# Perceiver-style layer on one core: order of the tail's stages, and which engine makes P's low halves

**Profiler page.** One profiled execution on the slowest core, in us unless ns is written; L12 is line 12 of the kernel. 1 busy time (PEld: TensorE's weight loads), 2 busy tenths in 40 slices (PEclk: granted clock), 3 DMA queues, 4 the chain that ended last, 5 costly groups with the idle time before them and its releaser, 6 DMA issues.

```text
span 1598.8 us, 23716 instructions
## 1 busy us (share of the span) xinstructions
PE 1505.9 (94%) x7342; PEld 693.4 (43%) x7342; DVE 882.1 (55%) x1872; ACT 594.9 (37%) x1129; POOL 162.8 (10%) x258
## 2 busy tenths in 40 slices
PE   8999999999999999999989999999999896776877
PEld 4444444444444444444444444444444343453422
DVE  2477877777426545555533556666555626585312
ACT  2745444444213444433221234444323113584211
POOL 0111111111000000000000000000000203474000
PEclk9999999999999999999999999999999998998688
DMA  8366666655352333311123233333212120001000
GB/s 303 88 184 181 191 179 169 157 147 133 107 123 76 105 105 95 102 59 52 46 66 92 67 105 101 102 99 105 85 47 84 46 67 1 1 9 21 0 0 27
DMA packets 150319, 149.12 MB, mean 93 GB/s; under 512 B 87680, under 2 KB 87936, under 8 KB 150272
## 3 DMA queue, kind: packets, MB, share of 16 engines
q1 hardware_dynamic: 150000, 147.46, 31.8%
q0 software_dynamic: 272, 1.05, 0.2%
HBM read 105.48 MB, written 25.17 MB: 82 GB/s over the span
## 4 chain that ended last, share of the span: by engine, by line
PE 87%; DVE 8%; ACT 2%; issue 1%; DMA 0%; POOL 0%; DVEq 0%; SPq 0%; POOLq 0%; ACTq 0%
PE banks L1351 86%; DVE aw L1231 1%; DVE junk L1237 1%; PE banks L1575 1%; DVE diag L1009 1%; DVE pn L1342 0%; DVE ea L1039 0%; ACT h L825 0%; ACT qu L598 0%; ACT pn L862 0%; PE banks L1354 0%; DVE st L904 0%; DVE junk L1238 0%; DMA pn<-in_wk 0%; DVE hs L877 0%
## 5 line engine op out<-in xcount | busy, mean ns | idle before, releaser
L1351 PE MATMUL banks<-ah,pn 128*128 128x512 f16 x2304 | 530.3, 380 | 6.5 <-DVE ah L1059 6.4
L1351 PE MATMUL banks<-qu,pt 128*128 128x512 f16 x2304 | 529.7, 379 | 5.9 <-DVE qu L1030 3.4
L1351 PEld LDWEIGHTS banks<-ah,pn 128*128 (+1 forms) x2304 | 223.4, 98 | 285.0 <-issue 16.3
L1351 PEld LDWEIGHTS banks<-qu,pt 128*128 128x128 f16 x2304 | 224.8, 98 | 280.8 <-DVE ea L1039 5.4
L678 ACT ACTIVATE ea<-banks,st 128x512 f32<-128x512 f32 x192 | 149.2, 777 | 512.8 <-DVE st L1049 512.8
L1059 DVE SCALAR_TENSOR_TENSOR ah<-ea,st,ah 128x512 f16<-128x512 f32 x192 | 144.3, 752 | 151.8 <-ACT ah L683 151.8
L1351 PE MATMUL banks<-pn 128*128 128x512 f16 (+1 forms) x608 | 186.4, 468 | 26.1 <-DVE pn L1342 17.7
L1047 DVE TENSOR_REDUCE st<-banks 128x1 f32<-128x512 f32 x192 | 132.5, 690 | 109.3 <-PE banks L1351 109.3
L683 ACT ACTIVATE ah<-ea,st 128x512 f16<-128x512 f32 x192 | 138.6, 722 | 81.6 <-DVE st L1057 81.6
L1062 DVE SCALAR_TENSOR_TENSOR acc<-ea,st,acc 128x512 f32<-128x512 f32 x192 | 143.2, 746 | 0.0
L1351 PEld LDWEIGHTS banks<-pn 128*128 128x128 f16 (+1 forms) x608 | 75.5, 127 | 129.7 <-issue 61.5
(11 more groups left out here) (218 smaller groups left out, 1079.5 us busy)
## 6 DMA issues: line engine op xcount, KB each, us to landing
pt<-pt_scratch SPq DMA_DIRECT2D x128, 256.0 KB, 2.6
wr<-weight_units SPq DMA_DIRECT2D x84, 256.0 KB, 2.6
cx<-in_ctx SPq DMA_DIRECT2D x64, 256.0 KB, 2.9
pt_scratch<-pt SPq DMA_DIRECT2D x64, 256.0 KB, 2.9
weight_units<-wr SPq DMA_DIRECT2D x28, 256.0 KB, 3.0
cx<-in_wqkv_t SPq DMA_DIRECT2D x24, 256.0 KB, 2.7
cx<-in_w_t SPq DMA_DIRECT2D x24, 256.0 KB, 2.7
cx<-in_w SPq DMA_DIRECT2D x24, 256.0 KB, 2.7
```

What stands on the lines that cost most here:

```text
L1351: return pe.matmul(o, w, r, start=start, stop=stop, **kw)
```

**Starting point.**

| what | value |
|---|---|
| median of 3 runs | 1598.27 us (1596.26 to 1600.45) |
| the profiled execution, its own time | 1600.77 us |
| its span in the profile | 1598.8 us |
| PE / DVE / ACT / POOL busy | 94% / 55% / 37% / 10% |
| mean granted TensorE clock | 0.971 |
| PE busy, of 30 us, in 1400 to 1430 (attention) | 22.11 us, clock 0.95 |
| PE busy, of 30 us, in 1550 to 1580 (feed-forward) | 23.93 us, clock 0.89 |

**Computes.**

```python
def reference(x, ctx_1024, ...):
    x = x + _L0_xattn_ref(_layernorm(x, axis=-1), ctx_1024, ...)     # 3 iterations, GRU
    x = x + _L0_attn_ref(_layernorm(x, axis=-1), w_qkv, w_out, q_norm_w, k_norm_w)
    x = x + _L0_ffn_ref(_layernorm(x, axis=-1), proj_w, anchors, routing_temp, w1, w2)
    return x

def _L0_attn_ref(x, w_qkv, w_out, q_norm_w, k_norm_w):               # H = 16, D = 32
    q, k, v = jnp.split(x @ w_qkv.T, 3, axis=-1)                     # each to (B, T, H, D)
    q = _rmsnorm(_rope(q), q_norm_w)
    k = _rmsnorm(_rope(k), k_norm_w)
    attn = jnp.einsum('bqhd,bkhd->bhqk', q, k) * scale
    attn = jax.nn.softmax(jnp.where(causal[None, None], attn, -jnp.inf), axis=-1)
    return jnp.einsum('bhqk,bkhd->bqhd', attn, v).reshape(B, T, C) @ w_out.T

def _L0_ffn_ref(x, proj_w, anchors, routing_temp, w1, w2):           # 6 experts of 256
    expert_weights, q = _router(x, proj_w, anchors, routing_temp)    # top 2, softmax
    h = jax.nn.gelu(jnp.einsum('btd,edh->bteh', x, w1))
    return jnp.einsum('bteh,ehd,bte->btd', h, w2, expert_weights)
```

**Modification.** Six parts, all of them orders or places; the arithmetic is the same.

1. GpSimd's rotary steps: the addition of product n+1 is issued between the scaling and the low half of product n. The turned copies of q and k are made three products behind (TensorE, ScalarE and VectorE) where they were two behind.
2. TensorE turns the layer norm's tiles 2 and 3 between the first and the second QKV product.
3. P's low halves (`low_p`) are made by VectorE, where GpSimd made them; the row maxima (`keep_m`) are copied by ScalarE, where VectorE copied them.
4. The last head's product with V comes before the output products of groups 1 to 3, where it came before those of groups 2 and 3.
5. Feed-forward: one hidden chunk comes before the router's product, and one more before the first expert product; ScalarE's cast of chunk q+1 is issued before the gelu of chunk q+4.
6. In the second iteration VectorE's norm step is issued two tiles later.

```diff
--- before.py
+++ after.py
@@ -575,21 +575,13 @@
                                    qk3[n % 2][:, :, 0], ALU.subtract).then_inc(qk3_low, 1)
 
             for n in range(2 * TT):
-                head_add(n)
+                if n == 0:
+                    head_add(0)
                 head_scale(n)
+                if n + 1 < 2 * TT:
+                    head_add(n + 1)
                 head_low(n)
 
-            def low_p(h, g):
-                a, b = P_SPAN[g]
-                pool.wait_ge(e_set, 2 * h + g + 1)
-                pool.wait_ge(p_high, 2 * h + g + 1)
-                if h >= 2:
-                    pool.wait_ge(pv_mm, h - 1)
-                pool.tensor_tensor(p_lo[h % 2][:, a:b], e32[h % 2][:, a:b], p_hi[h % 2][:, a:b], ALU.subtract).then_inc(p_low, 1)
-
-            for h in range(H):
-                low_p(h, 0)
-                low_p(h, 1)
             row_powers(1 + TT)
 
         @block.scalar
@@ -801,10 +793,10 @@
                                bias=st[:, 78:79]).then_inc(head_rms, 1)
                 if n + 1 < 2 * TT:
                     head_squares(n + 1)
-                if n >= 2:
-                    keep_qk(n - 2)
+                if n >= 3:
+                    keep_qk(n - 3)
                 head_high(n)
-            for n in range(2 * TT - 2, 2 * TT):
+            for n in range(2 * TT - 3, 2 * TT):
                 keep_qk(n)
 
             act.wait_ge(tail_set, 3)
@@ -812,6 +804,10 @@
                 act.wait_ge(qkv_mm, 2 * TT + i + 1)
                 act.activation(v_high[:, i, :, 0:HD], ps[i][:, :].rearrange("p (h d) -> p h d", h=H), ACT.Copy,
                                scale=S_V).then_inc(v_high_set, 1)
+
+            def keep_m(h):
+                act.wait_ge(m_turned, h + 1)
+                act.activation(qa_rows(h, slice(96, P)), S_BANK[2][96:P, :].bitcast(F16)[:, K:2 * K], ACT.Copy).then_inc(m_kept, 1)
 
             def exps(h, g):
                 a, b = P_SPAN[g]
@@ -828,11 +824,14 @@
                 act.wait_ge(att_set, 4 * (g + 1))
                 act.activation(att16[:, g, :, 0], att32[g % 2], ACT.Copy).then_inc(att_high, 1)
 
+            keep_m(0)
             for h in range(H):
                 exps(h, 0)
+                if h + 1 < H:
+                    keep_m(h + 1)
+                exps(h, 1)
                 if h >= 6 and h % 4 == 2:
                     att_halves((h - 6) // 4)
-                exps(h, 1)
             att_halves(HG - 1)
 
             def keep_xn(i):
@@ -857,9 +856,14 @@
             act.activation(rope_t[:, 2, 128:128 + TT * NE], rope_t[:, 2, 64:64 + TT * NE], ACT.Exp).then_inc(router_exps, 1)
             for q in range(4):
                 gelu(q)
-            for q in range(12):
+            def weighed_high(q):
                 act.wait_ge(hw_set, q + 1)
                 act.activation(hwh[:, 0, q], HW32[(q + 1) % 2], ACT.Copy).then_inc(hw_high, 1)
+
+            weighed_high(0)
+            for q in range(12):
+                if q + 1 < 12:
+                    weighed_high(q + 1)
                 if q + 4 < 12:
                     gelu(q + 4)
 
@@ -1101,9 +1105,12 @@
 
                     if it == 1:
                         tiles(dve, plain, 0, NG - 1)
-                        dve.wait_ge(norm_sum, 3)
-                        dve.tensor_scalar(aw[:, 88:92], ps[6][:, 0:4], S_W ** -2, TINY, ALU.mult, ALU.add).then_inc(norm_in, 1)
-                        tiles(dve, plain, NG - 1)
+                        for j in range(RING):
+                            plain(NG - 1, j)
+                            if j == 1:
+                                dve.wait_ge(norm_sum, 3)
+                                dve.tensor_scalar(aw[:, 88:92], ps[6][:, 0:4], S_W ** -2, TINY, ALU.mult, ALU.add)\
+                                    .then_inc(norm_in, 1)
                     else:
                         tiles(dve, plain, 0, 1)
                         dve.wait_ge(pool_pow, 4)
@@ -1238,9 +1245,13 @@
                 dve.scalar_tensor_tensor(qm[:, h % 4, :, 1], nm, 1 / S_MAX, qm[:, h % 4, :, 0], ALU.mult, ALU.subtract)\
                     .then_inc(m_set, 1)
 
-            def keep_m(h):
-                dve.wait_ge(m_turned, h + 1)
-                dve.tensor_copy(qa_rows(h, slice(96, P)), S_BANK[2][96:P, :].bitcast(F16)[:, K:2 * K]).then_inc(m_kept, 1)
+            def low_p(h, g):
+                a, b = P_SPAN[g]
+                dve.wait_ge(e_set, 2 * h + g + 1)
+                dve.wait_ge(p_high, 2 * h + g + 1)
+                if h >= 2:
+                    dve.wait_ge(pv_mm, h - 1)
+                dve.tensor_tensor(p_lo[h % 2][:, a:b], e32[h % 2][:, a:b], p_hi[h % 2][:, a:b], ALU.subtract).then_inc(p_low, 1)
 
             def normal(pair):
                 src = PV_BANK[pair % 2][:, 0:8 * VW].rearrange("p (h i d) -> p h i d", h=2, i=TT)
@@ -1264,14 +1275,13 @@
                 if h == 0:
                     for i in range(TT):
                         low_v(i)
-                    keep_m(0)
             for h in range(H):
-                if h + 1 < H:
-                    keep_m(h + 1)
+                low_p(h, 0)
                 if h + 2 < H:
                     for k in range(4):
                         s_maximum(h + 2, k)
                     set_m(h + 2)
+                low_p(h, 1)
                 if h >= 3 and h % 2 == 1:
                     normal((h - 3) // 2)
                 if h >= 7 and h % 4 == 3:
@@ -1576,12 +1586,14 @@
                 ins.then_inc(qk_turned, 1)
 
             turn_xn(0, 0)
-            for n in range(3 * TT):
-                if n + 1 < TT:
-                    turn_xn(0, n + 1)
+            turn_xn(0, 1)
+            qkv(0)
+            turn_xn(0, 2)
+            turn_xn(0, 3)
+            for n in range(1, 3 * TT):
                 qkv(n)
-                if n >= 2 and n - 2 < 2 * TT:
-                    turn_qk(n - 2)
+                if n >= 3 and n - 3 < 2 * TT:
+                    turn_qk(n - 3)
             pe.wait_ge(qk_kept, 2 * TT)
             pe.wait_ge(qk_kept_up, 2 * TT)
             pe.wait_ge(mask_set, 2)
@@ -1663,10 +1675,9 @@
                     s_product(h + 2, 3)
             pe.wait_ge(att_set, H - 2)
             attention_out(0)
-            attention_out(1)
             pv(H - 1)
-            attention_out(2)
-            attention_out(3)
+            for g in range(1, HG):
+                attention_out(g)
             for i in range(TT):
                 turn_xn(1, i)
 
@@ -1693,13 +1704,15 @@
                     if q == 11:
                         ins.then_inc(y_mm, 1)
 
+            pe.wait_ge(xh_low, 2 * TT)
+            hidden(0)
             pe.wait_ge(x32_set, TT)
             for i in range(TT):
                 for c in range(C):
                     ins = mm(ps[3][:, i * NE:(i + 1) * NE], xnT[:, c, i * P:(i + 1) * P], pj[:, c * NE:(c + 1) * NE], c == 0, c == C - 1)
             ins.then_inc(z_mm, 1)
-            for q in range(3):
-                hidden(q)
+            hidden(1)
+            hidden(2)
             pe.wait_ge(w_set, 1)
             for i in range(TT):
                 ins = pe.transpose(ps[6][0:NE, i * P:(i + 1) * P], rope_t[:, 2, 64 + i * NE:64 + (i + 1) * NE], ident)
@@ -1709,14 +1722,15 @@
             pe.wait_ge(pickers_set, 2)
             weight_rows(0)
             weight_rows(1)
+            hidden(4)
             for q in range(12):
                 if q == 0:
                     pe.wait_ge(h_act, 4)
                 expert_out(q)
                 if q % 2 == 1 and q // 2 + 2 < NE:
                     weight_rows(q // 2 + 2)
-                if q + 4 < 12:
-                    hidden(q + 4)
+                if q + 5 < 12:
+                    hidden(q + 5)
 
 
 # ---- launch: one core; inputs and outputs as the reference has them ----
```

**Predicted.** It took TensorE's short bursts and waits for other engines in the last 280 us as the bound: 1598.3 - 29 (feed-forward) - 7 (QKV) - 2.7 (last head) + 3 (attention) = 1562.6, so about 1562 us, range 1554 to 1576.

**Outcome.** The kernel now needs 3.0% less time.

The changed kernel takes 1549.7 us (median of 4 runs, 1548.11 to 1550.95) against 1597.53 us before: the ratio is 0.9698, 95% interval 0.968 to 0.9715, a gain of 47.8 us. The profiled execution has a span of 1548.9 us and a mean granted TensorE clock of 0.983 (1598.8 us and 0.971 before).

A forecast was written before the change was run, and what follows sets the result against it.

The forecast's parts named there:

- The change acts only in the last 280 us: Whole kernel: the change matters only behind the three iterations, where TensorE works in short bursts and waits for other engines.
- The QKV stage: GpSimd's chain sets the pace; its new order and turning one product later remove 7 us of TensorE's 11.4 us wait.
- Attention: VectorE gets 26 us more, loses copies and tiny-step time; 9 us more work remains, 3 us of it on the path.
- the new subtractions: Attention, VectorE's low halves: 0.69 us for 512 columns, an estimated 0.95 us for 768, 16 times, 26 us more.
- the two tiny steps per head: Attention on VectorE: 0.675 us on average, 0.18 us where GpSimd was idle; should shrink by about 10 us.
- The earlier product of the last head: Last head's product before three output products instead of two: hides the 2.7 us of the transposing DMA.
- The feed-forward term: Feed-forward loop, the largest term: 29 us counted of 31 us of TensorE waits and the clock they cost.
- The waits: Feed-forward loop: TensorE waits about 2 us nine times for a cast behind a gelu, 17.7 us in all.
- The clock's share: Feed-forward loop: matmuls after a wait run slower, 1.9 us too many in about seven stretches, 13 us.
- two edits: Feed-forward loop: cast comes first and TensorE has one more hidden chunk in hand, so expert-product inputs should be in time.

**Why the prediction was right in direction and too small.**

The main cause of the 47.8 us is the feed-forward loop. Its order alone put back took 1576.5 us, so it is worth 26.8 us: 17.7 us in which TensorE waited nine times, eight of them (about 16 us) for a cast queued behind a gelu, and in that profile 6.7 us in matmuls at a lower clock. Filling those waits with matmuls whose result nobody reads took the time down to 1571.2 us and the granted clock of two stretches of the loop from 0.83 and 0.81 to 1.00, so the lower clock came from the idling itself.

Point by point:

- "The change acts only in the last 280 us" was false, and is the step that missed most. The moved norm step lies at 814 us. There VectorE sat 6.04 us on a semaphore with a tile's scores ready, TensorE then waited 4.05 us and ran 12 matmuls in 4.19 us where they take 2.75 us at full clock. With this step put back (together with the attention move, which lies behind that point) the last slot update, at about 1320 us, came 6.2 us later, 5.4 of them from the step; between the profiles before and after it moved by 4.8 us. The sum had nothing for it, though the wait of 4.0 us for VectorE's weights stands in the trace of the kernel before. Only the waits from 1310 us on had gone into the sum.
- The QKV stage was put at 7 us, for GpSimd's new order and the later turned copies together, and gained 11.4 us between the profiles. GpSimd's order alone is worth the 7 us: with it put back the kernel took 1556.4 us, 6.7 us more, and a round went from 3.85 back to 4.74 us. Missing was the rest: with GpSimd's order put back the stage still took 60.0 us, 4.8 us less than before. GpSimd's first addition starts 6.7 us behind the end of the first QKV product before and 4.3 us behind it after, because two layer-norm tiles are turned earlier; from the slot update on that is 1.85 us (17.93 us where it was 19.78 us), as the product itself ran at a lower clock in the second profile (5.27 us against 4.70). And one QKV product instead of two is left to do behind the last turned copy. How the 4.8 us divide between these two is not shown; neither was undone alone.
- Attention was charged 3 us for 26 us more work on VectorE. Against a kernel with the low halves back on GpSimd it cost 1.0 us (82.5 us against 83.5 us from the first maximum to the first residual add), no more than profiles of the same code differ by (82.4 to 83.5 us in six). The sizes of the work were right: the new subtractions took 0.69 and 0.96 us (0.69 and 0.95 forecast), and the two tiny steps per head fell from 0.71 and 0.29 us (0.68 and 0.35 in the kernel before) to 0.18 us each. What was wrong is the place of the cost. Up to the last low half the heads took 71.0 us where they took 72.7 with GpSimd, a gain of 1.7 us; the loss is one wait of 3.3 us behind them, in which TensorE's first output product waits for a normalising step of VectorE that is queued behind the last head's low halves.
- The earlier product of the last head was put at 2.7 us. With it, but with the low halves left on GpSimd, the stretch took 82.5 us against 85.1 us before, 2.6 us less, and TensorE's wait of 2.7 us for the transposing DMA was gone. It was not run alone.
- The feed-forward term, 29 us, was 2 us too large in the medians. The waits were exact in sum, though one of the nine, 1.5 us ahead of the first expert product, was behind no gelu. The clock's share was put at 13 us, as seven slow stretches of equal length. It was 6.7 us in the profile with the order put back, and 11.1 us in the profile before, in six stretches: those of 24 at 8.15 us once and 7.05 us three times for 5.37, one of 26 at 8.16 for 6.53, and the last, of 39, at 10.29 for 8.61. It differs between profiles of the same loop, and the forecast used the profile of one at 1600.77 us, 3 us above the median. The prediction credited two edits, and one would have done: with ScalarE's order put back alone the kernel took 1549.4 us, no change at all; with the chunk in hand put back alone it took 1553.5 us, 3.8 us more, since the wait ahead of the first expert product came back.

Added up: 26.8 (feed-forward) + 11.4 (QKV) + 5.4 (norm step; 4.8 between the profiles) + 2.6 (last head) - 1.0 (attention) = 45.2 us of the 47.8. What the last 2.6 us are was not settled. Two profiles with the same feed-forward order differ by more in the clock's share alone, 6.7 and 11.1 us, and the QKV stage of the same code took 51.9 to 53.5 us in six profiles.

On the clock, the Trainium skill's page "TensorE: Matmul & The Clock Gate", section "HAM oscillation — how this bites in real kernels", tells of a loop whose wait in every turn puts the array back on the cold clock each time. This case's traces agree in part: of the four stretches of 24 matmuls in the loop with the old order three took 7.04 or 7.05 us and one 5.37 us, full clock, though a wait of 2.0 us stood before it as well. On VectorE's tiny steps, the Trainium skill's page "SBUF — State Buffer", section "Who interferes with whom", says that VectorE and GpSimd share a port pair, and that when a VectorE instruction in a two-port mode, which its `tensor_scalar` can enter, meets GpSimd, the first to issue holds the pair for its whole instruction. The trace agrees: the 4-column `tensor_scalar` took between 0.175 and 1.56 us with GpSimd's subtractions about, and 0.176 to 0.177 us, all 16 times, without them. In the profiles before and with the low halves back on GpSimd, each of the 24 tiny steps that took longer than 0.2 us started while GpSimd ran a subtraction and ended within 0.05 us of its end. That the port pair is what they wait for is not shown by a run.

**What to carry to other kernels.**

Look in each engine's list for an instruction that others wait for standing behind one that needs work just issued: moving one of the two, or keeping one more piece of work in hand, is enough to break the dependence. Here the chunk in hand alone gave the whole gain and the new order alone all but 3.8 us of it. The same pattern is still in the changed kernel: TensorE waits 3.3 us for a normalising step that VectorE has behind the last low halves. No run moved that step. Price such a wait on TensorE by its length and by the matmuls behind it, since the waits here cost 17.7 us and the lower clock 7 to 11 us more. And before summing, place every hunk of a diff in the span and read the waits there, also a three-line one far from the rest.

**What the runs showed of the hardware that was not expected.**

- More matmuls made the kernel faster: 64 spare ones in the waits took 5.3 us off.
- A wait of 2.0 us is not always followed by a lower clock. In the kernel with the feed-forward order put back, of the four stretches of 24 matmuls, one behind a wait of 1.5 us and three behind 2.0 us, three took 7.04 or 7.05 us and one 5.37 us, while those of 26 took 6.53 us each, the same as with the waits filled; in the kernel before one of those took 8.16 us. The waits of about 1.1 us in the QKV stage before were followed by 12 matmuls in 2.59 us, full speed.
- A step of four columns on VectorE took 0.18 us by itself and up to 1.56 us when it started while GpSimd ran a subtraction, and it then ended within 0.05 us of the subtraction's end, all 24 times.
